# A two-layer image kernel: the last stage's loads, sums and output transfers in another order and other sizes

### What is the reference?

```python
# layer 0: x1 = x + upfirdn/leaky-relu/upfirdn of the group-normalised x
x = x + _L0_conv_ref(_gn(x), L0_conv_f)
# layer 1: spectral convolution: rfft2, 64 x 64 modes at two corners, a low-rank contraction, irfft2
x = x + _L1_conv_ref(_gn(x), L1_conv_a1, L1_conv_b1, L1_conv_c1, L1_conv_d1,
                     L1_conv_a2, L1_conv_b2, L1_conv_c2, L1_conv_d2)
```

### What was edited?

x1 is laid out in DRAM as [group of 16 images][image of a quad][row][quad][column]. The first stage's store writes it with 512 B pieces on the DRAM side, where it wrote 8 KB per partition. In the last stage a partition now holds four rows of one image of each quad, not one row of every image: x1 is loaded as 8 KB per partition in one 1 MB transfer, three groups ahead, and the output is stored as 2 KB pieces from places of its own (`yq`). To get the rows there, ScalarE's copy to `zb` reads PSUM with a stride of four elements, and VectorE's addition reads `xq` in four runs of 128. The spectra are loaded by 16 images (1 MB, 8 KB per partition) into a ring of eight places, five groups ahead. The TensorE loop is over one batch and not over two.

```diff
             def store(h, par):
                 sp.wait_ge(e_x1, 4 * h + 4)
-                sp.dma_start(x1[:, bass.ds(16 * h, 16), :],
-                             x1b[:, 4 * par:4 * par + 4].rearrange("p q i w -> p (q i) w")).then_inc(x1_st[par], 16)
+                sp.dma_start(x1[bass.ds(h, 1)].rearrange("o i p q w -> p (o q) i w"),
+                             x1b[:, 4 * par:4 * par + 4]).then_inc(x1_st[par], 16)
...
+        CH = HALF * IMGS
         ring = ctx.enter_context(nc.psum_tensor("ring3", [128, 8, 512], F32))
         iy = sb("iy", [128, W])
         ix = sb("ix", [128, H])
-        F = sb("F", [128, 2, C, 2 * MODES])
-        zb = sb("zb", [128, 2, IMGS * H])
-        xq = sb("xq", [128, 4, HALF * IMGS, W])
+        F = sb("F", [128, 8, CH, 2 * MODES])
+        zb = sb("zb", [128, 2, ROWS, IMGS, H // ROWS])
+        xq = sb("xq", [128, 4, ROWS, HALF, W])
+        yq = sb("yq", [128, 4, HALF, ROWS, W])
...
-        out_v = out.rearrange("b c h w -> h (b c) w")
+        o_st = [sem(f"o_st{n}") for n in range(4)]
+
+        out_v = out.rearrange("b c h w -> (b c) h w").rearrange("(q i) (a r) w -> (i a) q (r w)", i=IMGS, r=ROWS)
...
-            def load_f(b, e):
-                sp.dma_start(F[:, e].rearrange("p o m -> p (o m)"),
-                             fd_v[bass.ds(b, 1)].rearrange("b p m -> (b p) m"),
-                             max_dma_last_dim=16384).then_inc(f_ld[e], 16)
+
+            def load_f(b, n):
+                sp.dma_start(F[:, n].rearrange("p o m -> p (o m)"),
+                             fd[bass.ds(b, 1), :, CH * n:CH * n + CH].rearrange("b p o m -> (b p) (o m)")
+                             ).then_inc(f_ld[n], 16)
 
             def load_x(h, e):
-                for n in range(2):
-                    sp.dma_start(xq[:, e, 8 * n:8 * n + 8, :],
-                                 x1[:, bass.ds(16 * h + 8 * n, 8), :]).then_inc(r_ld, 16)
+                sp.dma_start(xq[:, e].rearrange("p r q w -> p (r q w)"),
+                             x1[bass.ds(h, 1)].rearrange("o i (a r) q w -> (o i a) (r q w)", r=ROWS)
+                             ).then_inc(x_ld[e], 16)
 
             def store(h, e):
                 sp.wait_ge(e_o, 4 * (h + 1))
-                sp.dma_start(out_v[:, bass.ds(16 * h, 16), :], xq[:, e]).then_inc(o_st[e % 2], 16)
-
-            for e in range(2):
+                sp.dma_start(out_v[:, bass.ds(4 * h, 4), :], yq[:, e].rearrange("p q r w -> p q (r w)")
+                             ).then_inc(o_st[e], 16)
+
+            for e in range(4):
                 sp.sem_inc(o_st[e], 16)
-            load_f(0, 0)
-            load_x(0, 0)
-            sp.wait_ge(r_ld, 32)
-            load_x(1, 1)
-            load_f(1, 1)
-            with sp.Fori(0, B // 2 - 1) as b2:
-                for b in range(2):
-                    for n in range(8):
-                        h = 16 * b2 + 8 * b + n
-                        sp.wait_ge(r_ld, 32 * (h + 2))
-                        sp.wait_ge(o_st[n % 2], 16 * (8 * b2 + 4 * b + n // 2 + 1))
-                        load_x(h + 2, (n + 2) % 4)
-                        store(h, n % 4)
-                    sp.wait_ge(p_z, 32 * (2 * b2 + b + 1))
-                    load_f(2 * b2 + b + 2, b)
-            for h in range(48, 64):
-                if h < 62:
-                    sp.wait_ge(r_ld, 32 * (h + 2))
-                    sp.wait_ge(o_st[h % 2], 16 * (h // 2 + 1))
-                    load_x(h + 2, (h + 2) % 4)
-                store(h, h % 4)
-            for e in range(2):
-                sp.wait_ge(o_st[e], 16 * 33)
+            for n in range(3):
+                load_f(0, n)
+                load_x(n, n)
+            for n in range(3, 5):
+                load_f(0, n)
+
+            def half(b, n):
+
+                h = 8 * b + n
+                if not isinstance(b, int) or h + 5 < 64:
+                    wait(sp, p_z, 4 * h - 8)
+                    load_f(b + (n + 5) // 8, (n + 5) % 8)
+                if not isinstance(b, int) or h + 3 < 64:
+                    wait(sp, e_o, 4 * h)
+                    load_x(h + 3, (n + 3) % 4)
+                store(h, n % 4)
+
+            for n in range(8):
+                half(0, n)
+            with sp.Fori(1, B - 1) as b:
+                for n in range(8):
+                    half(b, n)
+            for n in range(8):
+                half(B - 1, n)
+            for e in range(4):
+                sp.wait_ge(o_st[e], 16 * 17)
...
-            def quad(q, k, first):
-
-                if k < 64:
-                    if k % 32 == 0:
-                        pe.wait_ge(f_ld[k // 32], first)
-                    wait(pe, e_z, q - 3)
-                    for m in range(IMGS):
-                        mm = pe.matmul(ring[:, k % 4, 128 * m:128 * m + 128], F[:, k // 32, 4 * (k % 32) + m, :],
-                                       ix[:], start=True, stop=True)
-                    mm.then_inc(p_z, 1)
+            def quad(b, k):
+                if k % 4 == 0:
+                    pe.wait_ge(f_ld[k // 4], 16 * (b + 1))
+                wait(pe, e_z, 32 * b + k - 3)
+                for m in range(IMGS):
+                    mm = pe.matmul(ring[:, k % 4, 128 * m:128 * m + 128], F[:, k // 4, 4 * (k % 4) + m, :],
+                                   ix[:], start=True, stop=True)
+                mm.then_inc(p_z, 1)
 
             def final(q, k):
                 pe.wait_ge(e_z, q + 1)
                 wait(pe, e_o, q - 3)
-                for m in range(IMGS):
-                    mm = pe.matmul(ring[:, 4 + k % 4, 128 * m:128 * m + 128], zb[:, k % 2, 128 * m:128 * m + 128], iy[:],
+                for m in range(ROWS):
+                    mm = pe.matmul(ring[:, 4 + k % 4, 128 * m:128 * m + 128],
+                                   zb[:, k % 2, m].rearrange("p i a -> p (i a)"), iy[:],
                                    start=True, stop=True)
                 mm.then_inc(p_o, 1)
 
-            def pair(b2, start):
-                for k in range(64):
-                    quad(64 * b2 + k, k, 16 * (b2 + 1))
-                    if not (start and k == 0):
-                        final(64 * b2 + k - 1, (k - 1) % 4)
-
-            pair(0, True)
-            with nc.Fori(1, B // 2, engines=ON_PE, hint_back_edge=True) as b2:
-                pair(b2, False)
+            for k in range(32):
+                quad(0, k)
+                if k > 0:
+                    final(k - 1, (k - 1) % 4)
+            with nc.Fori(1, B, engines=ON_PE, hint_back_edge=True) as b:
+                for k in range(32):
+                    quad(b, k)
+                    final(32 * b + k - 1, (k - 1) % 4)
             final(NQ - 1, 3)
...
-                act.activation(zb[:, k % 2, :], ring[:, k % 4, :], ACT.Copy).then_inc(e_z, 1)
+                act.activation(zb[:, k % 2].rearrange("p r i a -> p r (i a)"),
+                               ring[:, k % 4].rearrange("p (g r) -> p r g", r=ROWS), ACT.Copy).then_inc(e_z, 1)
...
-                    h = 4 * i + k // 4
-                    dve.wait_ge(r_ld, 32 * (h + 1))
+                    e, q = divmod(k, 4)
+                    if q == 0:
+                        dve.wait_ge(x_ld[e], 16 * (i + 1))
+                        dve.wait_ge(o_st[e], 16 * (i + 1))
                     dve.wait_ge(p_o, 16 * i + k + 1)
-                    x_ = xq[:, k // 4, 4 * (k % 4):4 * (k % 4) + 4, :].rearrange("p i w -> p (i w)")
-                    dve.tensor_tensor(x_, x_, ring[:, 4 + k % 4, :], ALU.add).then_inc(e_o, 1)
+                    dve.tensor_tensor(yq[:, e, q], xq[:, e, :, q, :],
+                                      ring[:, 4 + k % 4, :].rearrange("p (r w) -> p r w", r=ROWS), ALU.add
+                                      ).then_inc(e_o, 1)
...
-    x1 = nc.dram_tensor("x1", (H, B * C, W), F32, kind="Internal").ap()
+    x1 = nc.dram_tensor("x1", (NQ // HALF, IMGS, H, HALF, W), F32, kind="Internal").ap()
```

More of the change, by code:

```diff
@@ L48 @@
 APP1_AT, OUT_AT, APP0_AT = (3, 3, 5, 5), (7, 7, 9, 9), (11, 11, 14, 14)
+ROWS = 4
 ON_PE = bass.OrderedEngineSet([mybir.EngineType.PE])
@@ L1213, in phase3 @@
         ix = sb("ix", [128, H])
-        F = sb("F", [128, 2, C, 2 * MODES])
-        zb = sb("zb", [128, 2, IMGS * H])
-        xq = sb("xq", [128, 4, HALF * IMGS, W])
+        F = sb("F", [128, 8, CH, 2 * MODES])
+        zb = sb("zb", [128, 2, ROWS, IMGS, H // ROWS])
+        xq = sb("xq", [128, 4, ROWS, HALF, W])
+        yq = sb("yq", [128, 4, HALF, ROWS, W])
         c_ld = sem("c_ld3")
-        f_ld = [sem("f_ld0"), sem("f_ld1")]
-        r_ld = sem("r_ld")
+        f_ld = [sem(f"f_ld{n}") for n in range(8)]
+        x_ld = [sem(f"r_ld{n}") for n in range(4)]
         p_z = sem("p_z")
@@ L1224, in phase3 @@
         e_o = sem("e_o")
-        o_st = [sem("o_st0"), sem("o_st1")]
-        fd_v = fd.rearrange("b s o m -> b s (o m)")
-        out_v = out.rearrange("b c h w -> h (b c) w")
+        o_st = [sem(f"o_st{n}") for n in range(4)]
```

(11 more changed lines are left out.)

### Where does the old version spend its time?

One profiled execution on the slowest core, in us unless ns is written; L12 is line 12 of the kernel. 1 busy time (PEld: TensorE's weight loads), 2 busy tenths in 40 slices (PEclk: granted clock), 3 DMA queues, 4 the chain that ended last, 5 costly groups with the idle time before them and its releaser, 6 DMA issues. The chain is left out here.

```text
span 5673.9 us, 209006 instructions
## 1 busy us (share of the span) xinstructions
PE 4971.0 (88%) x83616; PEld 4392.5 (77%) x83616; DVE 4285.9 (76%) x6708; ACT 3400.1 (60%) x6347; POOL 2561.0 (45%) x2565
## 2 busy tenths in 40 slices
PE   8989989989889899899896499999999999978888
PEld 6877877777777777777786488888888888868888
DVE  7878868878778688788785788888888888862323
ACT  6757757757567577576673266666666666652222
POOL 6747747747567477476572133333333333320000
PEclk9999999999999999999998599999999999988989
DMA  1131131131221311311214022222222222239999
GB/s 53 57 90 51 57 91 50 57 91 50 73 76 50 91 58 50 91 58 55 86 57 138 16 74 74 74 72 70 71 71 71 74 74 74 74 111 347 358 348 321
DMA packets 586295, 553.87 MB, mean 98 GB/s; under 512 B 15028, under 2 KB 540212, under 8 KB 573108
## 3 DMA queue, kind: packets, MB, share of 16 engines
q1 hardware_dynamic: 585780, 546.48, 29.8%
HBM read 277.99 MB, written 268.44 MB: 96 GB/s over the span
## 5 line engine op out<-in xcount | busy, mean ns | idle before, releaser
L1153 DVE TENSOR_TENSOR Ml<-ring,Mh 128x1024 f16<-128x1024 f32 x1024 | 1199.6, 1219 | 200.3 <-ACT Mh L1120 192.7
L243 POOL TENSOR_TENSOR Y<-Yf,Y 128x532 f16<-128x532 f32 x1024 | 1210.3, 1195 | 139.5 <-ACT Y L477 97.3
L1120 ACT ACTIVATE Mh<-ring 128x1024 f16<-128x1024 f32 x1024 | 986.4, 1022 | 320.1 <-PE ring L1054 319.4
L1054 PE MATMUL ring<-wcur,b_hi 64*128 64x128 f16 x16384 | 747.7, 217 | 205.1 <-DVE Ml L1153 138.6
L277 PE MATMUL ring<-uth,A 128*128 128x266 f16 x6144 | 817.0, 283 | 34.0 <-issue 16.9
L1054 PEld LDWEIGHTS ring<-wcur,b_hi 64*128 64x128 f16 x16384 | 609.6, 94 | 275.2 <-DVE Ml L1153 156.3
L658 DVE TENSOR_TENSOR Yf<-ring,L 128x532 f32<-128x532 f32 x1024 | 686.2, 707 | 112.0 <-ACT L L473 99.2
L277 PEld LDWEIGHTS ring<-uth,A 128*128 128x128 f16 x6144 | 612.0, 100 | 191.6 <-issue 29.8
L1054 PE MATMUL ring<-wcur,b_lo 64*128 64x128 f16 x8192 | 715.6, 216 | 0.0
L236 POOL CAST Y<-Yf 128x532 f16<-128x532 f32 x512 | 320.7, 626 | 720.1 <-DVE Yf L658 719.6
L473 ACT ACTIVATE L<-ring 128x532 f32<-128x532 f32 x1024 | 603.4, 606 | 55.5 <-PE ring L277 44.4
(11 more groups left out here) (139 smaller groups left out, 9721.5 us busy)
## 6 DMA issues: line engine op xcount, KB each, us to landing
xb<-in_x SPq DMA_DIRECT2D x128, 512.0 KB, 4.3
x<-x1b SPq DMA_DIRECT2D x64, 1024.0 KB, 6.3
spec<-sp_out SPq DMA_DIRECT2D x256, 256.0 KB, 2.6
xin<-spec SPq DMA_DIRECT2D x128, 512.0 KB, 6.4
fd<-ft SPq DMA_DIRECT2D x128, 512.0 KB, 4.3
F<-fd SPq DMA_DIRECT2D x8, 8192.0 KB, 27.6
xq<-x SPq DMA_DIRECT2D x128, 512.0 KB, 5.3
out<-xq SPq DMA_DIRECT2D x64, 1024.0 KB, 8.4
```

The costliest lines, as they stand in the source:

```text
L243: pool.tensor_tensor(Y[:, e, 1, m], Yf[:, m], Y[:, e, 0, m], ALU.subtract).then_inc(e_yl, 1)
L1054: mm = pe.matmul(ring[:, UNIT_PAIR[n], t, 128 * k:128 * k + 128], b[r, z, 4 * u + k, :], wcur[r, z, w, :], start=(part == 0), stop=(part = ...
L1120: act.activation(hi, ps, ACT.Copy).then_inc(e_hi, 1)
L1153: dve.tensor_tensor(lo, ps, hi, ALU.subtract).then_inc(e_lo, 1)
```

### How long did it take before?

| what | value |
|---|---|
| median of 3 runs | 5682.46 us (5677.47 to 5682.6) |
| the profiled execution, its own time | 5676.09 us |
| its span in the trace | 5673.9 us |
| TensorE busy over the span | 4971.0 us (88%) |
| first matmul of the last stage starts | 5110.7 us |
| last stage's reads and writes: F, x1, output | 67.1 MB each, 201.3 MB |
| `F` transfers in the last stage | 8 of 8192 KB |
| x1 transfers in the last stage | 128 of 512 KB |
| output transfers | 64 of 1024 KB |
| x1 store of the first stage | 64 of 1024 KB |

### What did the forecast say?

The prediction took DMA transfers to bound the last stage: head, 483 us of work and 8 us of tail make 497 us, 96 less than before; with 1 us allowed for the x1 store, 5682.5 becomes 5588 us, 8 in 10 between 5560 and 5630.

### Faster or slower?

The kernel now needs 1.7% less time.

The changed kernel takes 5587.55 us (median of 4 runs, 5582.0 to 5595.12) where the kernel before took 5682.53 (4 runs in the same comparison). The ratio is 0.9828, 95% interval 0.9812 to 0.9843. The profiled execution took 5585.79 us, its span is 5583.7 us.

The account below looks back on a forecast made before the run.

Parts of the forecast that it names:

- the wait for the first spectra: Last stage: TensorE's 30.2 us wait for the first F becomes about 6, its first load going from 8 MB to 1 MB.
- The work of TensorE in the last stage: Last stage: 256 quads at 1.79 us take 458 us; all bytes at 432 GB/s would need 466 us.
- Loads keep 432 GB/s beside the stores: Last stage: 134.2 MB were counted at 432 GB/s, the rate of the 8 MB F loads alone.
- an extra per piece: Last stage DMA: 512 B pieces run at about 265 GB/s, an extra per piece that leaves 2 KB pieces near 370.
- The term for the 2 KB stores: Last stage output: 67.1 MB at 370 GB/s, added to 134.2 MB at 432 for 492 us.
- 483 us of work and 8 of tail: Last stage after the first wait: 483 us of work and 8 us of tail; with the head, 497 us together.
- the 9 us that the prediction took off the work without a row: Last stage: transfers sum to 492 us, work was put at 483, part of first and last transfers lying inside head and tail.
- TensorE's halts of 80.2 us: Last stage: 7 waits behind F loads that block x1; with small F pieces five groups ahead, they return only through bandwidth.
- The x1 store of the first stage: First stage: 512 B pieces cost more DMA time, but engines are 0.31 busy there; 1 us allowed.
- the strided copy of ScalarE: ScalarE's copy with a stride has more than a microsecond to spare per quad.
- The rival: Last stage: about 335 GB/s limits mixed reading and writing, 201.3 MB still need 600 us, kernel 5700 us; slower given 0.04.

### Why was the prediction right in its time, and where its steps missed?

The kernel took 5587.55 us, 0.983 of the time before, for 5588 us predicted. The main cause of the gain is that the last stage was limited by DMA time, and the output in 512 B pieces made it dear: with the 512 B output pieces put back alone (the rows of the output then go to other places), the kernel took 5675.4 us (ratio 0.9978) and the last stage 578.9 us in place of 496.6. The second cause, without which the first gives little, is the spectra in 1 MB transfers: with 8 MB transfers put back (and x1 two ahead, in three places) it took 5669.5 us (ratio 0.9967), with two ahead alone 5595.0 us (0.9828, as the changed kernel). The time came out right although the wait for the first spectra was put too low and the work too high; the two misses cancel, and that is luck.

- *The work of TensorE in the last stage is 458 us, the rest is transfers; if all bytes went at 432 GB/s they would need 466.* Borne out. In the changed kernel the DMA engines are busy without a gap at 420 GB/s, and TensorE is busy for 195 of 200 us. Both limits are near there.
- *Loads keep 432 GB/s beside the stores; 512 B pieces run near 265 GB/s because of an extra per piece, 2 KB pieces near 370.* There is an extra per piece, and its sum came out: the stage pays 13.4 ns for each 512 B piece more of an engine (82.3 us for 6,144), for 12 predicted (67.1 MB take 253 us at 265 GB/s and 155 at 432; 98 us over 8,192 pieces per engine). How it is made up was missed. By their packets the pieces themselves are cheaper, 27.1 ns for 512 B and 84.2 ns for 2 KB, which on 16 engines is 302 and 389 GB/s, and an extra of 8.1 ns. The rest is in the loads: their 8 KB packets take 310.7 ns beside 2 KB stores and 361.5 beside 512 B ones, 52 us for the 1,024 of an engine. The prediction charged this to the pieces, which is why its total is near and its rate for 2 KB pieces too low. The term for the 2 KB stores was set too low at 370 GB/s: with loads at 432, the mean of 420.5 GB/s leaves 67.1 / (201.3/420.5 - 134.2/432) = 399 for them, and their packets show 389. The Trainium skill, page "DMA: Bandwidth & Descriptors", section "Why small descriptors are slow (HBM only)", names a fixed cost of about 3 cycles for each packet, an estimate of 3.5 ns at the fabric's 850 MHz that its section "Where 436 GB/s comes from" gives. The packets here show 8.1 ns, over twice that, and the measurement decides.
- *The wait for the first spectra falls from 30.2 to about 6 us.* This step failed: it is 12.9 us. TensorE had begun to wait at 5087.1 us, but the first transfer was issued only at 5094.95 us, after the last store of the second stage, and landed after 4.9 us. The 7.8 us ahead of the issue were in the 30.2 us too (before, the wait began at 5080.5 and the issue came at 5088.27) and no size of transfer takes them away. So the part that the smaller transfer does shorten fell from 22.4 us to 5.1. The timeline of SyncE in the changed kernel, start and length:

```profile
5088.31 1.00 SPq L987 DMA_DIRECT2D fd<-ft  x2
...
5094.95 0.33 SPq L1240 DMA_DIRECT2D F<-fd  x1
```

- *Behind the wait for the first spectra, 483 us of work and 8 of tail.* They are 483.7 us together, 7 less than expected. The 2 KB stores at 389 to 399 GB/s in place of 370 are worth 9 to 13 us (67.1 MB take 181 us at 370, 172 at 389 and 168 at 399); how the rest falls on the tail and on the 9 us that the prediction took off the work without a row was not measured. This miss and that of the wait cancel: the stage was put at 497 us and takes 496.6.
- *With small transfers of spectra, TensorE's halts of 80.2 us can only come back through bandwidth.* This was the right reading of them, and the runs make it sharper. With the spectra in 1 MB transfers but the output in 512 B pieces in the old layout, the long halts vanished and 80.7 us of short ones took their place, at 592.2 us for the stage. There the halts of before were only the places where a shortage of DMA time came to light. With 2 KB pieces, the same 8 MB transfers did cost time of their own: seven halts, 62.0 us in all, and 30.0 us for the first spectra, while the DMA engines had time to spare (share 0.96 and 368 GB/s from 5300 to 5500 us, for 1.03 and 421).
- *The x1 store of the first stage costs 1 us; the strided copy of ScalarE has room.* With the store put back to 8 KB pieces the kernel stands at ratio 0.983 with an equal last stage, so no cost of the pieces in time can be shown, though they take 54 us more of each DMA engine in a stage where these are mostly idle (share 0.31 in a window of the kernel before); the first stage ended at 3032 to 3036 us in the two kernels with the old layout and at 3038 to 3048 in the others, a few us that one trace each does not settle. ScalarE's copy takes 597 ns with its stride of four elements, as without.
- *The rival: some 335 GB/s is a limit of reading and writing together.* It fell: reads and writes together run at 420 GB/s.

On that last point the Trainium skill, page "DMA: Bandwidth & Descriptors", section "Where 436 GB/s comes from", gives 435 GB/s as the ceiling of the ports into SBUF and about 358 as the share of one core in the DRAM that binds such transfers. The 420 and 432 GB/s of these traces agree with the first and are above the second; this core runs alone. Whoever had taken the 348 to 356 GB/s of the kernels with 512 B pieces for that limit would have seen no gain in the change: a matching figure is not yet the cause.

### What carries over to other kernels?

When the DMA share stands at 1 over a whole stage, ask what a busy engine delivers, not only whether it is busy: count the pieces, and compare a stretch of large ones with a mixed one in the same trace. Small pieces can also be paid for by others: look at how long the packets of the loads beside them take. Small output pieces and one long transfer in the queue each hid the gain of removing the other here (20 us with large pieces alone, 1 to 15 with small transfers of spectra and the pieces left small, 97 together, of a stage of 593), so an experiment with one of them alone is no verdict on the pair. And a wait that ends with a transfer has a part ahead of its issue, which a smaller transfer leaves as it is: look for the issue in the timeline first.

### What did the runs show of the hardware?

- Each 512 B output piece beyond the 2 KB ones cost the last stage 13.4 ns per DMA engine (82.3 us for 6,144 pieces per engine); each 4 KB x1 piece beyond the 8 KB ones about 9 ns (4.6 us for 512), from one trace.
- The median packet took 27 ns for 512 B, 84 for 2 KB, 159 for 4 KB, 309 for 8 KB and 611 for 16 KB in the last stages of these kernels. That is about 8 ns and 37.7 ns for each 1,024 B, worked out from these five.
- Packets of another size can get longer: the 8 KB loads took 310.7 ns on average beside 2 KB stores and 361.5 beside 512 B ones, with a tenth of them at 498 ns or more. The cause is open.
- With many transfers waiting in the queue, the issue itself can take the time. In the changed kernel SyncE spends 5.46 us (median of 64) on issuing one 1 MB transfer of spectra, where such an issue takes 0.33 us with an empty queue (the issues of x1 and of the output between them take 0.4 to 1.7 us; why they are shorter is open), and from 5300 to 5400 us the chain that ended last lies on this line for 78.5% of the time. Rows of the timeline, start, length and what it was:

```profile
5342.90 5.33 SPq L1240 DMA_DIRECT2D F<-fd  x1
...
5350.96 5.22 SPq L1240 DMA_DIRECT2D F<-fd  x1
```

- At equal piece sizes the kernel with the old x1 layout (partitions 512 KB apart in DRAM) moved 348 GB/s and the one with the new layout 356, 13 us of the stage. The 8 KB packets took 373.2 and 361.5 ns, 12 us for the 1,024 of an engine, so the time lies in the loads. The two differ in the copies as well, and the layout was not tried by itself.
